# A decoder block's self-attention: the first row stacked by half heads, the first gate weights loaded later, and the second rows' side products spread over more units

**Trace summary.** The page is one execution under the profiler, slowest core; times in us unless marked ns, Lnnn a source line. Parts: engine busy times, 40 slices in busy tenths (PEclk is TensorE's granted clock), DMA queues, the critical chain, the costliest instruction groups (busy, mean ns, idle before and its releaser), DMA issues.

```text
span 1127.1 us, 28590 instructions
## 1 busy us (share of the span) xinstructions
PE 1067.6 (95%) x11089; PEld 918.2 (81%) x11089; DVE 671.4 (60%) x1318; ACT 647.9 (57%) x873; POOL 555.2 (49%) x678
## 2 busy tenths in 40 slices
PE   7989999999999989999999998999999999999996
PEld 7867777777877766777777776799999999999995
DVE  4688887888888887788787887323424222222221
ACT  2466666566666666777676766444455444444441
POOL 6545454353544233444555566367754544444442
PEclk9999999999999999999999999999999999999998
DMA  8673553737345434665666668575532333333322
GB/s 217 178 184 103 149 139 94 182 102 178 106 110 161 102 101 100 180 176 138 145 143 153 146 173 260 122 162 58 46 54 47 48 49 49 51 51 48 48 43 24
DMA packets 174562, 130.22 MB, mean 116 GB/s; under 512 B 60810, under 2 KB 162927, under 8 KB 174432
## 3 DMA queue, kind: packets, MB, share of 16 engines
q1 hardware_dynamic: 155280, 106.79, 36.4%
q0 software_dynamic: 15840, 18.77, 12.3%
q10 hardware_dynamic: 3312, 2.85, 0.9%
HBM read 88.29 MB, written 40.08 MB: 114 GB/s over the span
## 4 chain that ended last, share of the span: by engine, by line
PE 48%; DMA 6%; issue 2%; DVE 2%; ACT 1%; SPq 1%; another core or an unknown queue 1%; POOL 0%; POOLq 0%; ACTq 0%
PE ps_scores L1991 22%; PE ps_out L2026 10%; PE ps_turn L1854 3%; DMA weights<-q_scr 3%; PE ps_misc L1886 2%; PE ps_out L1866 2%; PE ps_scores L1841 2%; PE ps_misc L1807 1%; PE ps_turn L1970 1%; DMA q_scr<-qp 1%; PE ps_misc L1874 1%; PE ps_scores L1834 1%; DMA weights<-k_scr 1%; PE ps_misc L1880 1%
## 5 line engine op out<-in xcount | busy, mean ns | idle before, releaser
L1991 PEld LDWEIGHTS ps_scores<-xgT,weights 128*128 128x128 f32 x2240 | 260.1, 192 | 5.4 <-ACT xgT L2223 2.2
L1991 PE MATMUL ps_scores<-xgT,weights 128*128 128x128 f32 x2240 | 262.3, 275 | 1.1 <-ACT xgT L2223 1.0
L2508 DVE TENSOR_TENSOR gate<-ps_scores,silu 128x512 f32<-128x512 f32 x70 | 48.4, 692 | 241.5 <-ACT silu L2239 216.0
L960 ACT ACTIVATE weights<-ps_scores 128x1024 f32<-128x1024 f32 x128 | 127.1, 1023 | 77.5 <-PE ps_scores L632 61.7
L2239 ACT ACTIVATE silu<-ps_scores 128x512 f32<-128x512 f32 x70 | 41.8, 597 | 199.8 <-PE ps_scores L1991 192.1
L2026 PE MATMUL ps_out<-w2s,gate 128*128 x552 | 130.6, 379 | 0.0
L2232 ACT COPY weights<-weights 128x2048 f32 x68 | 129.9, 1910 | 0.3 <-issue 0.2
L2026 PEld LDWEIGHTS ps_out<-w2s,gate 128*128 128x128 f32 x552 | 99.5, 190 | 10.7
L1133 DVE TENSOR_REDUCE sa_rowmax<-ps_turn 128x8 bf16<-128x1024 f32 x64 | 77.8, 1215 | 34.0 <-PE ps_turn L609 34.0
L965 ACT CAST weights<-ps_scores 8x1024 bf16<-8x1024 f32 x64 | 64.3, 1005 | 51.9 <-PE ps_scores L623 51.8
L1677 POOL DMA_INDIRECT table<-entry,slot_i x64 | 65.0, 1016 | 44.6 <-PE ps_out L1866 15.5
(11 more groups left out here) (332 smaller groups left out, 2130.4 us busy)
## 6 DMA issues: line engine op xcount, KB each, us to landing
weights<-w_scr SPq DMA_DIRECT2D x60, 256.0 KB, 4.0
weights<-q_scr SPq DMA_DIRECT2D x96, 128.0 KB
ks<-w_scr SPq DMA_DIRECT2D x24, 256.0 KB, 4.0
weights<-k_scr SPq DMA_DIRECT2D x48, 120.0 KB
w_scr<-wp SPq DMA_DIRECT2D x7, 768.0 KB, 3.8
q_scr<-qp SPq DMA_DIRECT2D x14, 384.0 KB
weights<-in_w1T SPq DMA_DIRECT2D x10, 512.0 KB
weights<-in_w3T SPq DMA_DIRECT2D x10, 512.0 KB
```

The source lines that it names most:

```text
L960: act.activation(probs[s % 2][:], m.scores[s % 2][:], ACT.Exp, scale=SCALE).then_inc(exped, 1)
L1991: mm = pe.matmul(h_ps[r % 2][:, j, c, :], weights[:, j, k, c * P:(c + 1) * P], xgT[r % 2][:, k, :], start=(k == 0), stop=(k == DT - 1))
```

**Starting point.**

| | before |
|---|---|
| median of 3 runs | 1132.21 us (1126.55 to 1137.25) |
| the profiled execution's own time | 1128.92 us |
| its span | 1127.1 us |
| PE busy | 1067.6 us (95%) |
| VectorE (DVE) busy | 671.4 us (60%) |
| ScalarE (ACT) busy | 647.9 us (57%) |
| POOL busy | 555.2 us (49%) |
| PE waits for `gs` loads, 58 to 420 us | 1.8 us in 3 waits |

**Reference program.**

```python
# x (16, 256, 256) f32; ctx_1024 (16, 120, 256); each layer is pre-norm and adds to x
x = x + attn(layernorm(x), ...)      # self-attention with local windows and global tokens
x = x + xattn(layernorm(x), ctx, ctx, mask, ...)   # cross-attention, 120 keys
x = x + ffn(layernorm(x), ...)       # 8 experts, top 2

def attn(x):                         # H = 16 heads of 16, windows of 128, G = 64 tokens a kind
    x = x + pos_emb
    local = softmax(w @ w.T / 4) @ w              # per window and head; w is x by windows
    comp = conv1d(x, conv_w, stride 4) + conv_b   # one compressed token for 4 rows
    gt = concat([comp, global_memory])            # 128 global tokens
    glob = softmax(x @ gt.T / 4) @ gt             # per head
    mix = sigmoid(concat([local, glob]) @ gate_w + gate_b)
    return (mix * local + (1 - mix) * glob) @ out_w + out_b
```

**Change tried.** Row 0's q and k stacks are loaded by halves of eight heads, each half with a semaphore of its own, and the first pair's tokens likewise; DVE, not POOL, splits the first pair's tokens, and ACT's queue stores them. The second row's store and stack come after row 0's halves, and row 1's keys and values and pair 1's rows are stored ahead of the loads of `gate_w`, `out_b` and `out_w`. `g_scr` has its two halves of a token side by side. In the second row of every pair but the last, `turn_g` moves from behind unit 2's scores to behind unit 4's; its copy on ACT moves from unit 1 to unit 3; POOL's `split_g` moves from the row's start to behind `values_of` and `difference`. In those rows the gate's first half is done in two parts, and in every odd row the projection is. Fewer products are issued only to keep PE busy.

```diff
-    g_scr = [nc.dram_tensor(f"g_scr{i}", [3, D, GK], BF16, kind="Internal").ap() for i in range(2)]
+    g_scr = [nc.dram_tensor(f"g_scr{i}", [3, P, DT, GK], BF16, kind="Internal").ap() for i in range(2)]
 
...
-    def load_first_slots(queue, dst, scratch, parts, loaded, slots):
+    def load_first_heads(queue, f, dst, scratch, parts, loaded, slots):
         for s in slots:
-            queue.dma_start(dst[s:KS:SLOTS], scratch[parts[s]].rearrange("(h d) t -> d h t", d=HD))\
-                .then_inc(loaded[s % 3], 16)
+            queue.dma_start(dst[s:KS:SLOTS, f * HU:(f + 1) * HU, :],
+                            scratch[parts[s], f * P:(f + 1) * P, :].rearrange("(h d) t -> d h t", d=HD))\
+                .then_inc(loaded(s), 16)
+
+    def load_first_tokens(queue, f, loaded, slots):
+        for s in slots:
+            queue.dma_start(gs[0][s:KS:SLOTS, f * HU:(f + 1) * HU, :],
+                            g_scr[0][K_PARTS[s], :, f, :].rearrange("(h d) t -> d h t", d=HD)).then_inc(loaded(s), 16)
 
...
-                if paced and (s > 2 or under_way):
+                if s == 3 and store_of_g is not None:
+                    store_g(store_of_g)
+                if s > 2 or under_way:
                     sp.wait_ge(loaded[s % 3], before + 16 * (s // 3))
                 sp.dma_start(dst[s:KS:SLOTS], scratch[part].rearrange("(h d) t -> d h t", d=HD))\
                     .then_inc(loaded[s % 3], 16)
...
             sp.wait_ge(w_stored, 16)
             stack(qs[0][:, :, 1, :], rows, Q_PARTS, w_stacked, 0, False)
+            load_x(2)
+            load_ctx(2)
             stack(ks[0][:, :, 1, :], rows, K_PARTS, w_stacked, 32, True)
...
-            stack(ks[i].rearrange("k h r t -> k h (r t)"), w_scr[i], K_PARTS, w_stacked, 64 * p + 32, True)
+            stack(ks[i].rearrange("k h r t -> k h (r t)"), w_scr[i], K_PARTS, w_stacked, 64 * p + 32, True,
+                  store_of_g=p if p == 1 else None)
...
-            sp.dma_start(g_scr[i].rearrange("c (k p) t -> p c k t", p=P), gp[:]).then_inc(g_stored, 16)
+            sp.dma_start(g_scr[i].rearrange("c p k t -> p c k t"), gp[:]).then_inc(g_stored, 16)
...
-            stack(gs[i][:], g_scr[i], K_PARTS, g_stacked, 32 * p, False)
+            for s, part in enumerate(K_PARTS):
+                if s > 2:
+                    sp.wait_ge(g_stacked[s % 3], 32 * p + 16)
+                sp.dma_start(gs[i][s:KS:SLOTS].rearrange("d (k h) t -> d k h t", k=DT),
+                             g_scr[i][part].rearrange("(h d) k t -> d k h t", d=HD)).then_inc(g_stacked[s % 3], 16)
...
-        stack_first_row()
+        sp.wait_ge(row0_stored, 16)
+        load_first_heads(sp, 0, first_qs, first_row, Q_PARTS, heads_of_row0(0), range(SLOTS))
+        load_first_heads(sp, 0, first_ks, first_row, K_PARTS, heads_of_row0(0), range(3, SLOTS))
+        load_first_heads(sp, 1, first_qs, first_row, Q_PARTS, heads_of_row0(1), range(SLOTS))
+        load_first_heads(sp, 1, first_ks, first_row, K_PARTS, heads_of_row0(1), range(4))
+        sp.wait_ge(g_stored, 16)
+        load_first_tokens(sp, 1, heads_of_g(1), range(3))
         store_first_pair(1, w_stored)
-        store_g(0)
-        load_first_g()
+        store_keys_values(0)
+        stack_second_row()
+        store_w(1)
+        store_keys_values(1)
         sp.dma_start(gate_w[:], a["gate_w"].rearrange("(k p) o -> p k o", p=P)).then_inc(rest_in, 16)
         sp.dma_start(out_b[:], a["out_b"].unsqueeze(0).broadcast_to((P, D))).then_inc(rest_in, 16)
         sp.dma_start(out_w[:], a["out_w"].rearrange("(k p) o -> p k o", p=P)).then_inc(rest_in, 16)
-        stack_second_row()
-        store_keys_values(0)
-        load_ctx(2)
         for p in range(1, NP):
-            if p < NP - 1:
+            if 1 < p < NP - 1:
                 load_x(p + 1)
+            if p > 1:
+                store_w(p)
             stack_w(p)
-            store_g(p)
-            store_keys_values(R * p - 1)
+            if p > 1:
+                store_g(p)
+                store_keys_values(R * p - 1)
+            else:
+                load_g(p)
             load_ctx(R * p + 1)
-            load_g(p)
+            if p > 1:
+                load_g(p)
             store_keys_values(R * p)
             if p < NP - 1:
...
-        split_g(0)
...
-            if nxt and not even:
-                split_g(b // R + 1)
...
             if b > 0:
                 difference(b - 1)
+            if nxt and not even:
+                split_g(b // R + 1)
+            if b == 1:
+                for c in range(4):
+                    add_out_bias(c)
...
                 pool.tensor_scalar(gate_b[:], gate_b[:], 0.5, None, ALU.mult).then_inc(bias_set, 1)
-                for c in range(3):
-                    add_out_bias(c)
-            if ahead:
+            elif ahead:
                 add_out_bias(b + 3)
...
-                    pe.wait_ge(loaded, 64)
+            if b == 0 and s in (0, 2):
+                pe.wait_ge(row0_stacked[f], FIRST_HEADS)
             elif s == 0:
                 for loaded in w_stacked:
                     pe.wait_ge(loaded, 64 * p + 64)
...
-            if s == 1:
+            if b == 0 and s == 1:
+                pe.wait_ge(row0_stacked[2], FIRST_GLOBAL)
+            elif s == (1 if b else 3):
                 for loaded in g_stacked:
                     pe.wait_ge(loaded, 32 * p + 32)
...
+        def gate_part(b, o, parts):
+            if b + o == 0 and parts[0] == 0:
                 pe.wait_ge(rest_in, N_REST)
-            for i, c in enumerate((0, 2, 1, 3)):
+            for i in parts:
+                c = (0, 2, 1, 3)[i]
                 pe.wait_ge(att_read, OPR * b + OPR - (i < 2))
                 mm = pe.matmul(gate_place(b, o), gate_w[:, c, o * P:(o + 1) * P], attT[b % 2][:, c, :],
                                start=(i == 0), stop=(i == 2 * DT - 1))
-            mm.then_inc(gate_made, 1)
+            if parts[-1] == 2 * DT - 1:
+                mm.then_inc(gate_made, 1)
+
+        def gate(b, o):
+            gate_part(b, o, range(2 * DT))
+
+        def project_rows(b, n):
+            pe.wait_ge(mixed, b + 1)
+            for k in range(DT):
+                mm = pe.matmul(proj_place(b)[:, n * D:(n + 1) * D], mixT[:, k, n * P:(n + 1) * P], out_w[:, k, :],
+                               start=(k == 0), stop=(k == DT - 1))
+            if n == NT - 1:
+                mm.then_inc(proj_made, 1)
...
-        keep_warm(14)
+        keep_warm(6)
         turn_w(0, m.misc)
-        keep_warm(8)
+        keep_warm(12)
         turn_w(1, side[1])
         keep_warm(4)
...
+        turn_g(0, m.misc)
         turn_c(0, whole_out)
-        turn_g(0)
-        keep_warm(7)
...
         keys_values(0, whole_out)
         pe.wait_ge(dve_set, 1)
-        keep_warm(16)
+        keep_warm(14)
         scores(0, 0)
-        keep_warm(34)
+        keep_warm(22)
...
             if not old:
-                keep_warm(3)
...
                     turn_w(b + 2, m.misc)
                 else:
-                    turn_g(p + 1)
+                    gate_part(b - 1, 0, range(DT))
...
                 elif last:
                     pe.wait_ge(m.q_read, 2)
-                gate(b - 1, 0)
+                if nxt and not even:
+                    gate_part(b - 1, 0, range(DT, 2 * DT))
+                else:
+                    gate(b - 1, 0)
             values(b, 1)
 
             scores(b, 4)
             turn_max(b, 3)
             if (nxt or last) and even:
                 turn_w(b + 3, side[1])
+            elif nxt:
+                turn_g(p + 1, side[1])
...
                 pe.wait_ge(wT_read, b + 4)
+            elif nxt:
+                pe.wait_ge(gT_read, p + 2)
...
                 compress(p + 1, 1)
+            elif not even:
+                pe.wait_ge(tanh_done, DT * b)
+                project_rows(b - 1, 0)
...
+                if even:
+                    project(b - 1)
                 else:
-                    pe.wait_ge(tanh_done, DT * b)
-                project(b - 1)
+                    project_rows(b - 1, 1)
...
-        load_first_slots(act, ks[0][:, :, 0, :], first_row, K_PARTS, row0_stacked, range(4))
+        load_first_heads(act, 0, first_ks, first_row, K_PARTS, heads_of_row0(0), range(3))
+        copy_gT(0, m.misc)
+        first_g(0)
         copy_cT(0, whole_out)
-        copy_gT(0)
-        first_g(0)
+        act.wait_ge(g_split, 3)
+        act.dma_start(g_scr[0].rearrange("c p k t -> p c k t"), gp[:]).then_inc(g_stored, 16)
         act.wait_ge(pool_set, 9)
         copy_keys_values(0, whole_out)
         first_k(0)
         act.wait_ge(g_stored, 16)
-        load_first_slots(act, gs[0][:], g_scr[0], K_PARTS, g_stacked, range(3, SLOTS))
+        load_first_tokens(act, 0, heads_of_g(0), range(SLOTS))
+        load_first_heads(act, 1, first_ks, first_row, K_PARTS, heads_of_row0(1), range(4, SLOTS))
...
             if (nxt or last) and even:
                 copy_wT(b + 2, m.misc[:])
```

(111 more changed lines are left out.)

**Forecast.** PE, nearly always at work in the self-attention rows, was taken to set the time: 1132 - 3 (start) - 3 (odd rows) + 21 (token waits) = 1147 us, shaded to 1145 us, range 1125 to 1157.

**Effect.** The kernel now needs 2.3% more time.

The changed kernel takes 1157.49 us in the median of ten runs (1152.26 to 1164.16) against 1132.43 us, also of ten, for the kernel before on the same chip: a ratio of 1.0228, 95% interval 1.0195 to 1.0261. It is slower by 25 us, and the forecast range ended at 1157.

The account below looks back on a forecast made before the run.

Parts of the forecast that it names:

- the start: Row 0 starts about 3 us sooner, with DVE splitting tokens earlier and half the data per load; all on the path.
- the odd rows: In odd rows, splitting the gate and the projection evens out waits: 0.5 us a row, some 3 us over seven rows.
- The main cause: Next pair's tokens come later; PE waits 3 us net at the next even row's start, 21 us in seven pairs.
- The reason given for the late split: In row 3 POOL's split stands behind the difference, ends at about 123.2 us, and the store goes out 4.1 us later.
- the quieter queue: At even rows' starts, a quieter queue and other engines catching up make PE's wait 3 us net, not 4 us.
- the keys of pair 1: Pair 1 holds back half of its k loads behind the token store; no size given.

**Why the prediction was wrong, and where it was right.**

The forecast was 1145 us, 13 us slower; measured were 1157.49 us, 25 us slower (ratio 1.0228, interval 1.0195 to 1.0261).

The sum failed in two terms that it put at nothing: what the new waits do to PE's clock, 7.1 us, and about 6 us in row 1, 4.21 of it for the gate weights and 1.45 for pair 1's keys. Larger gains at the start and in the odd rows made up for part of this.

**The main cause was seen; that its size came out right was in part luck.** The forecast said that the next pair's tokens are split later in the second row of each pair, that their store and loads have no slack, and that PE would wait about 3 us in each of seven even rows, 21 us in all. PE's waits for these loads rose from 1.8 to 22.2 us. With PE's transpose of the tokens, ACT's copies and POOL's split put back to their earlier places and all else as changed, the kernel took 1122.69 us against 1125.05 us for the kernel before on that chip, a ratio of 0.9974: the late token chain is the cause of the whole net loss.

**The reason given for the late split was not the one that binds.** The forecast put it down to POOL's order, the split standing behind the difference of local and global. In the changed kernel's row 3 the difference ended at 121.54 us, and POOL then waited 1.23 us for ACT's bf16 copy of the tokens, since PE turns them two units later and ACT copies them behind a later exponential. With POOL's order put back alone the ratio was 1.0245 and the waits 22.1 us, as without it. With PE's and ACT's order put back alone, so that of the chain's new places only the forecast's reason was left, the ratio was 1.0063 and the waits 11.0 us, half of the forecast's 21. Either order holds the split up, and PE's and ACT's holds it longer.

The rest of the 3 us a pair came out of terms that offset each other. In row 3 the split ended 13.93 us behind the row's start, where the forecast had 14.72. Between the store and the first load passed 2.38 us, not 4.13: the quieter queue that the forecast counted on. But PE came to the wait 1.1 us sooner, as the odd row had become shorter, and what PE saved there it spent waiting.

**What an idle wait does to PE's clock was left out.** Behind six of the seven waits, those of 2.9 to 4.0 us, PE ran at a mean granted clock of 0.52 to 0.73 for 4 to 6 us; at row 4 eight bf16 products took 1.06 us in place of 0.61. The six even rows 4 to 14 together grew from 153.33 to 160.44 us, 7.1 us. With idle products in the wait the clock stayed at 1.00 and these rows took 152.94 us, though the data came no sooner; the ratio was then 1.0197. This agrees with the Trainium skill, "TensorE: Matmul & The Clock Gate", section "HAM oscillation — how this bites in real kernels": a product loop that waits for data in every tile pays for the return to the slow clock each time.

**The gate weights were left out.** Their loads moved behind the second row's stacks, pair 1's store and row 1's keys and values. The last of them was issued at 54.96 us, and row 1's gate, whose first half now comes a unit earlier, waited 4.21 us, until 61.81. With these loads ahead of pair 1's store, the wait was gone, row 2 began at 81.78 us in place of 85.70, and the ratio was 1.0183.

**The gains were real, but larger at first and then given back.** The forecast took 3 us at the start, all of it on the path, and 0.5 us an odd row. Row 0 began 4.74 us earlier. Odd rows lasted about 21.9 us without the wait, against 22.7, so 0.8 us each. With the token chain at its earlier places and the gate weights ahead of pair 1's store the kernel took 1122.03 against 1125.05 us, only 3 us better: of a lead of 4.6 us at row 0, 0.9 us was left at row 2, as PE waited 1.3 us for row 1's stacks and 2.1 us for pair 1's keys. So the start's gain did not stay on the path. With the token chain alone put back, most of the odd rows' gain went into even rows that were 0.9 us longer, where the first transpose waits for the row before's residual (5.0 us in seven waits).

**Account.** From the starts of the rows, the change after less before:

| | us |
|---|---|
| the start | -4.74 |
| row 0 | +0.43 |
| row 1: gate weights 4.21, keys of pair 1 1.45, tokens 1.13, other 0.37 | +7.16 |
| row 2 | -0.01 |
| odd rows 3 to 13: waits for tokens +19.2, the rest -5.1 | +14.12 |
| even rows 4 to 14 | +7.11 |

That makes 24.07 us at row 15, of 26.3 us in the spans; where the other 2.2 us arise is open. The forecast's own sum was 1147 us, shaded to 1145. It named the keys of pair 1, held back behind the token store, but gave them no price.

**What to carry to other kernels.**

Before an operation is moved to where its own engine has time, follow what it feeds to the first consumer that can't wait: here a split, a store and six loads stood between a transpose and a product that already waited 0.28 us for them. Price a new wait of the matrix engine at more than its idle time where the rows show the clock falling behind it: here 7 us came on top of 20. A start made 4.6 us earlier is worth only what the following stacks can keep up with, 0.9 us here.

**What the runs showed of the hardware.**

PE's clock fell to the 1.2 GHz level behind six waits of 2.9 to 4.0 us in the changed kernel and behind one of 4.21 us (0.52 over the next 3.1 us), and not behind one of 2.10 us. It was back at 1.00 within some 6 us of work: 0.52 over the 6.2 us behind the wait at row 6, then 1.00. It need not be low at once: at rows 8, 10 and 12 the eight products right behind the wait still took 0.61 us, and the low clock showed in the products behind them. The length of a wait alone does not decide: with one of the two orders put back the clock fell behind waits of 2.23 and 2.38 us and stayed at 1.00 behind one of 2.22 us.

A product of two 128x128 f32 tiles shows as two records of 0.118 us at full clock (18 products, 36 records, 4.24 us), so it costs twice what one record suggests.

The store of the tokens and the first of their loads were 3.7 to 4.9 us apart in the seven pairs of the kernel before, where the store went out 0.2 us behind the pair's stacks, and 2.3 to 2.6 us in the changed kernel, where it went out 3.7 to 5.2 us behind them. With the token chain at its earlier places and the new layout of the scratch kept they were again 3.5 to 4.8 us apart, so the layout is not what shortens it.
